# Raw expert weights one place up and on ScalarE's queue, a semaphore of its own for the convolution's constants

## The chip, the core and the metric

The kernel runs on one core of a Trainium2 chip. The metric is the device time of one execution in microseconds. TensorE, VectorE, ScalarE, GpSimd and SyncE each work through a program of their own and wait for one another by semaphores; SyncE only issues DMA transfers and waits.

## What is computed

Four rows of 512 tokens with 512 features go through a gated state-space layer and a gated mixture of experts:

```python
x = x + tanh(g_xattn) * ssm(ctx, z=layernorm(x), ...)   # projection 256 -> 512, causal convolution of 4 taps, SiLU,
                                                        # x_proj, softplus(dt), scan over 512 steps with 16 states
h = layernorm(x)
shared = (silu(h @ sh_gate.T) * (h @ sh_up.T)) @ sh_down.T          # 1408 wide
top 2 of 8 experts by softmax(h @ router.T)                         # each 352 wide
x = x + tanh(g_ffn) * (experts, weighted + sigmoid(h @ shared_gate.T) * shared)
```

## The kernel before, in words

**Blocks.** Each of the four rows is a block b = 0 to 3. The scan of a block is 32 steps (`SL`), each of one state pair and one of four tiles of 128 channels. VectorE scans, GpSimd multiplies the inputs (`inject`), ScalarE takes the decays' exponential, TensorE adds the products into `acc`. `scanning(bb)` is the scan of block bb with the shared MLP of block bb-1 beside it, `between(bb)` closes a block: residual, mean, variance, normalisation, router. In `between(3)` TensorE works through the 11 `down`s of block 2, with the mean, the variance, the router and four `turn`s (transposes of tokens) of block 3 among them. `closing()` is the shared MLP of block 3 alone: for each of CH = 11 chunks an `up` (24 matmuls of 512 columns in two PSUM banks, from the buffer `wup[c % 2]`) and a `down` (12 matmuls from `wdown[c % 2]`), in the order up(0), up(1), down(0), up(2), down(1), and so on. Weights are split in two float16 halves (high and low); the MLP's come ready split from DRAM (`up_split`, 512 KB a chunk, and `down_split`, 256 KB).

**Raw expert weights.** The 8 experts' weights come as float32 in 24 pieces, three an expert: two `x_up` of 704 KB and one `x_down` of 768 KB. ScalarE makes a piece's high half (`split_piece`, 1.4 to 1.5 us), VectorE its low half (`low_piece`, 1.6 to 1.8 us); both lie in `wall`, which is laid over `land`, the memory of the scan's buffers. Experts 0 to EARLY-1 (EARLY = 3) have their raw data in `land` one expert's place above their own (the place of expert e+1), the others in the two halves of `w32`, where piece j may be loaded only when piece j-2 has its low half. `arrived` waits for all three pieces of an early expert. All pieces are issued by SyncE, whose queue is served in the order of its program, and SyncE issues nothing while it waits. `beside_chunk` says how many pieces are split beside each chunk.

**Order on ScalarE in a closing chunk.** `both(c)` is the tanh of the gate half (`squash`, after the first 12 matmuls of `up(c)`) and the copy of the hidden rows' high half (`high`); the splits follow. On VectorE: `silu_gate`, `hidden`, `low`, then the low pieces. `down(c)` needs the low half of the hidden rows, `up(c+1)` the bank that `silu_gate(c)` frees.

**Token list.** After the routing of block 3 VectorE assigns places (`assign`), GpSimd issues 32 scatters into `list_dram` (L1695), waits for all, loads the list (L1698); VectorE turns it to float in chunk NP-1 = 7, TensorE transposes it, VectorE copies it to `listed` in chunk 8, GpSimd gathers tokens with it. Then 39 expert tiles run in a loop that TensorE bounds; its first step waits for all 24 pieces (`experts_lo`) and for `fin_ok` of the last block.

**Start.** SyncE issues the projection's weights, the context, then 16 constants on one semaphore `consts`. ScalarE and VectorE wait for all of them before anything else; `projected(0)` copies the projection's PSUM banks (tiles 2 and 3 need the banks of 0 and 1), `convolution(0)` runs four tiles on VectorE, `squash_conv` the tanh, `silu_u` follows, then `x_projection` on TensorE.

Of the kernel before, what the change touches and what calls it, by code (L numbers as in the profile page):

```python
# [65 lines left out]
EARLY = 3  # L66
# [44 lines left out]
def program(nc, x_nat, x_t, ctx_t, g_xattn, g_ffn, win_t, conv_w, conv_b, xproj_t, dt_t, dt_b, a_log, d_skip,  # L111
# [9 lines left out]
    with ExitStack() as ctx:  # L121
# [140 lines left out]
        names = """y_filled consts win_in const_dve const_act const_dve2 zeroed da_zero  # L262
# [21 lines left out]
        NCONST = 16 * 16  # L284
# [18 lines left out]

        def arrived(engine, j):

            if j // 3 < EARLY:
                engine.wait_ge(early_in[j // 3], 48)
            else:
                engine.wait_ge(raw_in[j % 2], 16 * (S_OF[j % 2] + (j - (3 * EARLY + (j - 3 * EARLY) % 2)) // 2 + 1))

# [15 lines left out]
        beside_chunk = [2, 3, 3, 3, 2, 2, 2, 2, 2, 2, 1]  # L326
        split_by = [sum(beside_chunk[:c + 1]) for c in range(CH)]
# [28 lines left out]
        def _(sp):  # L356
# [49 lines left out]
            def load_piece(j):  # L406
                e, src, cols, at, step, raw = piece(j)
                sp.dma_start(raw, src).then_inc(early_in[e] if e < EARLY else raw_in[j % 2], 16)

            def next_piece(j):  # L410
                sp.wait_ge(s["experts_lo"], j - 1)
                load_piece(j)
# [12 lines left out]
            load_ctx(0)  # L425
            for dst, src in (
                 (cw[:], conv_w), (cbias[:], conv_b), (xproj[:], xproj_t), (dtw[:], dt_t),
                (dtb[:], dt_b), (amat[:], a_log), (dhalf[:], d_skip), (rout[:], router_t), (ident[:], ident_in),
                (ident16[:], ident16_in), (tri[:], tri_in), (steps[:], steps_in), (index[:], index_in),
                (token[:], token_in),  # L430
                (gates[:, 0:1], bass.AP(g_xattn.tensor, 0, [[0, P], [1, 1]])),
                (gates[:, 1:2], bass.AP(g_ffn.tensor, 0, [[0, P], [1, 1]])),
            ):
                sp.dma_start(dst, src).then_inc(s["consts"], 16)
# [58 lines left out]
            def between(bb):  # L493
                b = bb - 1
                ahead = bb + 1 < B
                if ahead:
                    load_xn(bb + 1)
                else:
                    sp.wait_ge(s["prod_ready"], SL * B)
                for c in range(4, 7):  # L500
                    next_down(b, c)
                if ahead:
                    store_bc(bb + 1)
                    load_bc(bb + 1, 0)
# [13 lines left out]
            for j in range(AT_ONCE // 2, AT_ONCE):  # L518
                load_piece(j)

# [4 lines left out]
            store_base(b - 1)  # L525
            store_x16(b)
            for c in range(CH):
                g = CH * b + c
                if c + 2 < CH:
                    sp.wait_ge(s["u_ready"], g + 1)  # L530
                    load_up(c + 2)

                pieces = range(split_by[c - 1] + 2 if c else 0, split_by[c] + 2)
                pieces = [j for j in pieces if 3 * EARLY + 2 <= j < PIECES]
                for j in pieces[:1]:
                    next_piece(j)
                if c + 2 < CH:
                    sp.wait_ge(s["down_done"], g + 1)
                    load_down(b, c + 2)
                for j in pieces[1:]:  # L540
                    next_piece(j)
                if c == 0:
                    sp.wait_ge(s["base_out"], 16 * ET * b)
                    for j in range(AT_ONCE, 3 * EARLY + 2):
                        load_piece(j)
# [29 lines left out]
        def _(pe):  # L575
# [191 lines left out]
            def closing():  # L767
# [11 lines left out]
                for c in range(CH):  # L779
# [3 lines left out]
                    if c == CH - 4:  # L783
# [98 lines left out]
        def _(act):  # L882
# [141 lines left out]

            def split_piece(j):
# [4 lines left out]
                if e == E - 1:  # L1030
                    act.wait_ge(s["base_out"], 16 * ET * (B - 1))
# [22 lines left out]

            act.wait_ge(s["consts"], NCONST)
# [23 lines left out]
            def between(bb):  # L1079
# [51 lines left out]
            for t in range(ET):  # L1131
                rows_out(B - 1, t)
            router_exps(B - 1)
            both(0)
            both(1)

            act.wait_ge(s["lg_ok"], B)
            act.wait_ge(s["xl_ok"], ET * B)
            for c in range(CH):
                if c >= 2:  # L1140
                    both(c)
                for j in range(split_by[c] - beside_chunk[c], split_by[c]):
                    split_piece(j)
# [33 lines left out]
        def _(ve):  # L1177
# [328 lines left out]
            ve.memset(keep[:, :, 1:TT], 1.0)  # L1506
            ve.wait_ge(s["consts"], NCONST)
# [8 lines left out]
            convolution(0)  # L1516
# [21 lines left out]
            def between(bb):  # L1538
# [6 lines left out]
                centre(bb)  # L1545
                if ahead:
# [41 lines left out]
            route_choice(B - 1)  # L1588
            finish(B - 2)
            route_weights(B - 1)  # L1590

# [10 lines left out]
            for c in range(CH):  # L1602
                if c >= 2:
                    chunk(c)
                if c == NP - 1:
# [4 lines left out]
                if c == NP:  # L1610
# [170 lines left out]
```

## Time and profile before

| | us |
|---|---|
| median of 3 runs | 1211.83 (1209.8 to 1213.22) |
| the profiled execution | 1214.89 |
| its span, first to last instruction | 1213.1 |
| TensorE matmuls busy | 1007.3 (83%) |
| VectorE busy | 857.4 (71%) |
| ScalarE busy | 528.2 (44%) |
| GpSimd busy | 545.4 (45%) |
| DRAM read, written | 134.28 MB, 37.00 MB |

Moments are microseconds from the start of the span. L681 are the matmuls of `up`, L703 those of `down`, L591 the projection, L643 the router, L1032 `split_piece`, L1469 `low_piece`, L1391 `finish`. SPq is SyncE's queue of issues; the time beside an issue is what the issuing engine spent on it, the time to landing is counted from the issue to the end of the transfer.

### The profile page before, as it was taken

To read this page: it belongs to the slowest core of one execution; us is meant where nothing else is said; L and a number is where in the kernel's file an instruction comes from. 1 tells how busy PE (TensorE), PEld (TensorE's weight loads), DVE (VectorE), ACT (ScalarE), POOL (GpSimd) and SP (SyncE) were. 2 spreads that over 40 slices of the span, in tenths; PEclk is the share of its full clock that TensorE was granted. 3 is DMA by queue.
4 is the path that set the end of the run, shared out by engine and by line. 5 is a ranking of instruction groups with operands and counts; after the bars stand their busy time and mean duration, and the time that the engine had idled before them with its cause. 6 is when DMAs were issued, how large, how long until landed. Compare 5 with 4: busy or idle time off the path is not lost.

```text
span 1213.1 us, 13943 instructions
## 1 busy us (share of the span) xinstructions
PE 1007.3 (83%) x4476; PEld 488.9 (40%) x4477; DVE 857.4 (71%) x1129; ACT 528.2 (44%) x801; POOL 545.4 (45%) x283
## 2 busy tenths in 40 slices
PE   5455657799999998999999998984698999999960
PEld 1121212444443443444444443541244666666640
DVE  4899998889998789999689998164464333333353
ACT  3654435655444655443755443342334333433320
POOL 0276650477880358892167794137101111111255
PEclk7698888599999899999899999996899999999995
DMA  4445431352332454432354341486875222222368
GB/s 174 141 173 201 176 126 70 114 191 104 131 104 62 141 191 139 139 104 73 103 166 155 114 147 44 145 255 97 183 259 175 84 86 86 84 79 80 98 188 277
DMA packets 57711, 165.58 MB, mean 136 GB/s; under 512 B 8804, under 2 KB 9329, under 8 KB 56641
## 3 DMA queue, kind: packets, MB, share of 16 engines
q1 hardware_dynamic: 50928, 146.35, 37.0%
q0 software_dynamic: 6736, 18.66, 5.6%
q8 instruction: 24, 0.39, 0.1%
q14 instruction: 23, 0.18, 0.1%
HBM read 134.28 MB, written 37.00 MB: 141 GB/s over the span
## 4 chain that ended last, share of the span: by engine, by line
PE 58%; DVE 22%; issue 8%; DMA 5%; ACT 4%; POOL 2%; SPq 0%; DVEq 0%; POOLq 0%; ACTq 0%
PE ps_gu L681 12%; PE acc L805 12%; PE acc L622 9%; PE acc L703 8%; DVE land L1284 7%; PE ps_gu L830 6%; DVE land L1273 5%; DMA w<-x_up 2%; DMA wup<-up_split 2%; DVE land L1198 2%; PE ps_gu L591 2%; POOL land L1720 2%; PE ps L793 1%; PE ps L643 1%; DVE land L1294 1%
## 5 line engine op out<-in xcount | busy, mean ns | idle before, releaser
L1663 POOL TENSOR_TENSOR land<-land 128x1024 f32<-128x1024 f32 x124 | 377.2, 3048 | 214.1 <-DVE land L1258 103.5
L681 PE MATMUL ps_gu<-xh,wup 128*128 128x512 f16 x704 | 223.5, 386 | 50.3 <-DVE mbuf L1371 26.1
L1284 DVE TENSOR_TENSOR_SCAN land<-ps,land 128x512 f32<-128x512 f32 x192 | 227.1, 1210 | 0.4
L970 ACT ACTIVATE ps<-land,amat 128x512 f32<-128x512 f32 x192 | 132.5, 691 | 207.2 <-DVE land L1284 207.2
L622 PE MATMUL acc<-w,ident 128*128 128x512 f32 x384 | 184.5, 603 | 12.8 <-DVE w L1294 12.7
L805 PE MATMUL acc<-land,wup 128*128 x936 | 153.3, 314 | 0.0
L1705 POOL DMA_INDIRECT xst<-x_dram,listed x39 | 37.4, 959 | 244.9 <-PE ps L793 207.8
L681 PE MATMUL ps_gu<-xl,wup 128*128 128x512 f16 x352 | 136.2, 387 | 0.0
L681 PEld LDWEIGHTS ps_gu<-xh,wup 128*128 128x128 f16 x704 | 69.9, 99 | 161.9 <-issue 70.2
L622 PE MATMUL acc<-land,ident 128*128 128x512 f32 x128 | 76.5, 733 | 64.6 <-DVE land L1294 64.6
L1294 DVE TENSOR_TENSOR w<-land 128x1024 f32<-128x1024 f32 x96 | 117.5, 1224 | 5.5 <-PE acc L622 2.9
L622 PEld LDWEIGHTS acc<-w,ident 128*128 128x128 f32 x384 | 73.3, 193 | 85.0 <-issue 54.0
L805 PEld LDWEIGHTS acc<-land,wup 128*128 128x128 f16 x936 | 88.8, 98 | 41.1
L1492 DVE COPY wup<-ps 128x768 f16<-128x768 f16 x39 | 21.8, 558 | 106.0 <-PE ps L819 106.0
L830 PE MATMUL ps_gu<-land,wup 128*128 x351 | 82.1, 379 | 0.8 <-DVE wup L1492 0.8
L1675 POOL TENSOR_TENSOR xl<-land,xh 128x512 f16<-128x512 f32 x16 | 18.7, 1199 | 121.3 <-ACT xh L990 121.3
L622 PEld LDWEIGHTS acc<-land,ident 128*128 128x128 f32 x128 | 25.5, 221 | 115.3 <-DVE land L1294 95.3
L703 PE MATMUL acc<-wdown,land 128*128 128x512 f16 x252 | 63.3, 408 | 1.3 <-DVE land L1312 1.0
L1047 ACT ACTIVATE hhi<-mbuf 128x352 f16<-128x352 f32 x39 | 19.4, 497 | 88.8 <-DVE mbuf L1482 88.8
L1695 POOL DMA_INDIRECT list_dram<-token,pos x32 | 37.7, 1178 | 43.0 <-DVE past L1439 33.6
L681 PEld LDWEIGHTS ps_gu<-xl,wup 128*128 128x128 f16 x352 | 34.8, 99 | 49.0 <-issue 18.1
L830 PEld LDWEIGHTS ps_gu<-land,wup 128*128 128x128 f16 x351 | 34.3, 98 | 37.0 <-issue 0.9
(189 smaller groups left out, 1471.3 us busy)
## 6 DMA issues: line engine op xcount, KB each, us to landing
land<-bc_dram SPq DMA_DIRECT2D x32, 1024.0 KB, 5.4
wup<-up_split SPq DMA_DIRECT2D x44, 512.0 KB, 3.4
y_dram<-wdown SPq DMA_DIRECT2D x39, 256.0 KB, 2.0
w<-w_raw SPq DMA_DIRECT2D x11, 768.0 KB, 5.3
wdown<-down_split SPq DMA_DIRECT2D x32, 256.0 KB, 2.8
w<-x_up SPq DMA_DIRECT2D x10, 704.0 KB, 5.8
y_dram<-w_raw SPq DMA_DIRECT2D x24, 256.0 KB, 3.8
up_split<-wup SPq DMA_DIRECT2D x11, 512.0 KB, 2.6
```

The lines of the kernel that those rows point to most:

```text
L622: last = pe.matmul(acc[:, e, :], ident[:], slots[:, e % 2, n, :], start=False, stop=(n == 1 and u >= SL - ET), skip_group_check=True)
L681: last = pe.matmul(bank[:], wup[:, slot, at:at + P], rhs[:, k, :], start=(n == 0), stop=(n == UPS // 2 - 1), skip_group_check=True)
L703: last = pe.matmul(acc[:, m, :], lhs[:, P * m:P * (m + 1)], down_tile(slot, low), start=(c == 0 and n == 0), stop=(c == CH - 1 and n == 2) ...
L805: last = pe.matmul(bank, xgt[:, slot, (ET * xlow + k) * P:(ET * xlow + k + 1) * P], wall[:, bass.ds(e, 1), at:at + I_MOE].rearrange("p a b ...
L830: last = pe.matmul(ps_y[slot][:], ht[:, slot, (KH * hlow + k) * P:(KH * hlow + k + 1) * P], wall[:, bass.ds(e, 1), at:at + DI].rearrange(" ...
L970: act.activation(ps[n], delta[:, e, :], ACT.Exp, scale=amat[:, e, 2 * t + n:2 * t + n + 1])\
L1273: ve.tensor_tensor_scan(st[:, e % 2, :, :].rearrange("p n l -> p (n l)"), da_bank0[e % 2].rearrange("p n l -> p (n l)"), dbu[:, e % 2, :, ...
L1284: ve.tensor_tensor_scan(st[:, e % 2, n, :], ps[n], dbu[:, e % 2, n, :], 0.0, ALU.mult, ALU.add).then_inc(s["scan_n"], 1)
L1294: ve.tensor_tensor(slots[:, e % 2, :, :], st[:, e % 2, :, :], bc[:, t % 2, 2:4, :], ALU.mult)\
L1663: pool.tensor_tensor(dbu[:, e % 2, :, :], du[:, e:e + 1, :].broadcast_to([P, 2, L]), bc[:, t % 2, 0:2, :], ALU.mult).then_inc(s["dbu_ready ...
L1695: pool.indirect_dma_start(list_dram, rows(ap=pos[:, k, t:t + 1], axis=0), token[:, t:t + 1], None)\
L1705: pool.indirect_dma_start(xst[:, i % 2, :], None, x16_dram, rows(ap=listed[:, i:i + 1], axis=0))\
```

## The change

Four things, in the order of the program. (1) `conv_w` and `conv_b` get a semaphore `conv_in`, `consts` counts 14; ScalarE runs `projected(0)` first and VectorE `convolution(0)` before both wait for the other constants. (2) EARLY becomes 7: only expert 7 has its raw data in `w32`. (3) SyncE issues pieces 0 and 1 ahead of `next_down(4)` and 2 to 5 where it issued 0 to 2; all others are issued by ScalarE, in groups between its operations, each group behind waits for what lay in its place; piece 23 right before its split. Pieces 0 to 4 are split before the first chunk, 0 and 1 before `token_rstd` of the last block, and the chunks get 1, 2, ..., 2, 1, 1. In the closing SyncE issues MLP tiles and stores alone. (4) The list is turned, transposed and copied one chunk later.

```diff
-EARLY = 3
+EARLY = E - 1
-        NCONST = 16 * 16
+        NCONST = 16 * 14
+        def piece_sem(j):
+            return early_in[j // 3] if j // 3 < EARLY else raw_in[0]
...
             if j // 3 < EARLY:
                 engine.wait_ge(early_in[j // 3], 48)
             else:
-                engine.wait_ge(raw_in[j % 2], 16 * (S_OF[j % 2] + (j - (3 * EARLY + (j - 3 * EARLY) % 2)) // 2 + 1))
+                engine.wait_ge(raw_in[0], 16 * (S_OF[0] + (2 if j < PIECES - 1 else 3)))
...
-        beside_chunk = [2, 3, 3, 3, 2, 2, 2, 2, 2, 2, 1]
-        split_by = [sum(beside_chunk[:c + 1]) for c in range(CH)]
+        ahead_pieces = 5
+        beside_chunk = [1, 2, 2, 2, 2, 2, 2, 2, 2, 1, 1]
+        split_by = [ahead_pieces + sum(beside_chunk[:c + 1]) for c in range(CH)]
...
+            sp.dma_start(cw[:], conv_w).then_inc(s["conv_in"], 16)
+            sp.dma_start(cbias[:], conv_b).then_inc(s["conv_in"], 16)
...
                     sp.wait_ge(s["prod_ready"], SL * B)
+                    for j in range(2):
+                        load_piece(j)
                 for c in range(4, 7):
                     next_down(b, c)
...
-                    for j in range(AT_ONCE // 2):
+                    for j in range(2, AT_ONCE):
                         load_piece(j)
...
-            for j in range(AT_ONCE // 2, AT_ONCE):
-                load_piece(j)
-
             b = B - 1
             sp.wait_ge(s["down_done"], CH * b)
             load_down(b, 0)
             load_down(b, 1)
-            store_base(b - 1)
             store_x16(b)
             for c in range(CH):
                 g = CH * b + c
                 if c + 2 < CH:
                     sp.wait_ge(s["u_ready"], g + 1)
                     load_up(c + 2)
-
-                pieces = range(split_by[c - 1] + 2 if c else 0, split_by[c] + 2)
-                pieces = [j for j in pieces if 3 * EARLY + 2 <= j < PIECES]
-                for j in pieces[:1]:
-                    next_piece(j)
-                if c + 2 < CH:
-                    sp.wait_ge(s["down_done"], g + 1)
-                    load_down(b, c + 2)
-                for j in pieces[1:]:
-                    next_piece(j)
                 if c == 0:
-                    sp.wait_ge(s["base_out"], 16 * ET * b)
-                    for j in range(AT_ONCE, 3 * EARLY + 2):
-                        load_piece(j)
+                    store_base(b - 1)
+                elif c + 1 < CH:
+                    sp.wait_ge(s["down_done"], g)
+                    load_down(b, c + 1)
...
+            def load_piece(j):
+                e, src, cols, at, step, raw = piece(j)
+                if j == 3 * 2:
+                    act.wait_ge(s["down_done"], CH * (B - 2) + 8)
+                if j == 3 * 3:
+                    act.wait_ge(s["down_done"], CH * (B - 1))
+                    act.wait_ge(s["var_ok"], B)
+                if j == 3 * 4:
+                    act.wait_ge(s["x1_ps"], ET * B)
+                    act.wait_ge(s["yg"], ET * B)
+                if j == 3 * 5:
+                    act.wait_ge(s["lg_ok"], B)
+                    act.wait_ge(s["xl_ok"], ET * B)
+                if j == 3 * 6:
+                    act.wait_ge(s["base_out"], 16 * ET * (B - 1))
+                if j == PIECES - 1:
+                    act.wait_ge(s["experts_lo"], j - 1)
+                act.dma_start(raw, src).then_inc(piece_sem(j), 16)
...
+            projected(0, range(ET))
             act.wait_ge(s["consts"], NCONST)
...
-            act.wait_ge(s["const_dve2"], 3)
-            projected(0, range(ET))
             squash_conv(0, range(ET))
+            act.wait_ge(s["const_dve2"], 4)
...
                     squares(bb)
+                    split_piece(0)
+                    split_piece(1)
                     token_rstd(bb)
                     x_high(bb, range(ET))
+                    split_piece(2)
+                    split_piece(3)
...
-            for t in range(ET):
-                rows_out(B - 1, t)
+            rows_out(B - 1, 0)
             router_exps(B - 1)
+            rows_out(B - 1, 1)
+            for j in range(6, 9):
+                load_piece(j)
+            rows_out(B - 1, 2)
+            split_piece(4)
+            rows_out(B - 1, 3)
+            for j in range(9, 12):
+                load_piece(j)
             both(0)
+            for j in range(12, 18):
+                load_piece(j)
             both(1)
-            act.wait_ge(s["lg_ok"], B)
-            act.wait_ge(s["xl_ok"], ET * B)
             for c in range(CH):
                 if c >= 2:
                     both(c)
+                if c == 2:
+                    for j in range(18, PIECES - 1):
+                        load_piece(j)
                 for j in range(split_by[c] - beside_chunk[c], split_by[c]):
+                    if j == PIECES - 1:
+                        load_piece(j)
                     split_piece(j)
```

On VectorE, `ve.wait_ge(s["conv_in"], 32)` and `convolution(0)` go ahead of its wait for `consts`, `low_piece(0)` and `low_piece(1)` behind `centre` of the last block, 2 and 3 behind `route_choice(B - 1)`, 4 behind `route_weights(B - 1)`.

## Rows read from the trace of the kernel before

**Rows 1.** page, part 4: the chain that ended last, shares by engine.

```profile
PE 58%; DVE 22%; issue 8%; DMA 5%; ACT 4%; POOL 2%; SPq 0%; DVEq 0%; POOLq 0%; ACTq 0%
```

**Rows 2.** chain in order of time, closing MLP: start us, us, what.

```profile
794.45 5.34 PE ps_gu L681 x24
...
810.78 24.30 DMA wup<-up_split
...
845.73 5.18 PE ps_gu L681 x24
850.91 2.60 PE acc L703 x12
...
853.90 15.53 DMA w<-x_up
```

**Rows 3.** groups by line, 794.4 to 922.4: busy us, ns, idle, releasers.

```profile
L681 PE MATMUL ps_gu<-xh,wup 128*128 128x512 f16 x176 | 59.0, 409 | 33.0 <-DMA wup<-up_split 22.9 <-DVE mbuf L1371 8.8 <-issue 1.2
```

**Rows 4.** windows: length, busy us (count) of each engine, PEclk, DMA share, GB/s.

```profile
808.00:836.00 28.00, 8.56 (x39) 3.63 (x38) 15.90 (x13) 12.31 (x11) 22.28 (x19) 0.72 0.95 183
836.00:850.00 14.00, 14.00 (x56) 5.94 (x55) 5.18 (x17) 4.08 (x5) 10.96 (x11) 0.84 0.37 19
850.00:870.00 20.00, 13.13 (x53) 5.22 (x50) 6.82 (x6) 4.30 (x5) 3.89 (x4) 0.91 0.94 153
```

**Rows 5.** issues at 810.8, 846.1, 854.6, 884.4: count, KB, us to landing.

```profile
wup<-up_split SPq DMA_DIRECT2D x1, 512.0 KB, 24.3
...
wup<-up_split SPq DMA_DIRECT2D x1, 512.0 KB, 10.7
...
wup<-up_split SPq DMA_DIRECT2D x1, 512.0 KB, 16.1
...
wup<-up_split SPq DMA_DIRECT2D x1, 512.0 KB, 5.7
```

**Rows 6.** timelines, start: start us, us, what, count, [idle before, releaser].

```profile
6.06 6.18 PE L591 MATMUL ps_gu<-land 128*128 128x512 f32 x8 [6.06 <-DMA land<-ctx_t]
...
14.58 1.08 ACT L895 ACTIVATE land<-ps_gu 128x512 f32<-128x512 f32 x2 [0.58 <-issue]
...
15.29 0.55 DVE L1194 TENSOR_SCALAR land<-land,cw,cbias 128x512 f32<-128x512 f32 x1 [0.60 <-ACT land L895]
...
26.55 2.49 DVE L1211 SCALAR_TENSOR_TENSOR land<-land 128x512 f32<-128x512 f32 x4
```

**Rows 7.** timelines before the router, and the landing of the piece issued at 760.75.

```profile
758.38 1.28 ACT L982 ACT_TABLE_LOAD   x1
...
765.83 0.63 ACT L984 ACTIVATE mbuf<-mbuf 128x512 f32<-128x512 f32 x1
...
771.40 3.64 PE L643 MATMUL ps<-land 128*128 128x9 f32 x32
...
land<-x_up SPq DMA_DIRECT2D x1, 704.0 KB, 4.2
```

**Rows 8.** GpSimd's scatters (ns min/median/max, first, last start), list load.

```profile
L1695 POOL DMA_INDIRECT list_dram<-token,pos x32: 957/962/2139, 806.8 to 852.7; - x32
...
865.03 0.58 POOL L1698 DMA_DIRECT2D rows_i<-list_dram  x1 [11.11 <-DMA list_dram<-token,pos]
```

**Rows 9.** the last piece: landing, high half, low half, finish.

```profile
w<-x_down SPq DMA_DIRECT2D x1, 768.0 KB, 4.5
...
919.14 1.48 ACT L1032 ACTIVATE land<-w 128x1536 f16<-128x1536 f32 x1 [0.48 <-DMA w<-x_down]
...
920.65 1.76 DVE L1469 SCALAR_TENSOR_TENSOR land<-w,land 128x1536 f16<-128x1536 f32 x1 [1.27 <-ACT land L1032]
922.43 2.73 DVE L1391 SCALAR_TENSOR_TENSOR x1tok<-acc,sgt,x1tok 128x512 f32<-128x512 f32 x4
```

**Rows 10.** timeline of SyncE's issues: start us, us of the issuing engine, what, count.

```profile
760.75 0.91 SPq L408 DMA_DIRECT2D land<-x_up  x2
...
810.78 1.20 SPq L394 DMA_DIRECT2D wup<-up_split  x1
```

More of the change, by code:

```diff
@@ L260, in program @@
         ps = [ps_01[:, 0, :], ps_01[:, 1, :]]
-        names = """y_filled consts win_in const_dve const_act const_dve2 zeroed da_zero
+        names = """y_filled consts conv_in win_in const_dve const_act const_dve2 zeroed da_zero
             ctx_in xn_in xt_in bn_stats bn_aggr ln1 rstd_ok shift_ok z_ok tz_ok gate_ok inproj xp_ok conv tanh_u u_ok
@@ L407, in load_piece @@
                 e, src, cols, at, step, raw = piece(j)
-                sp.dma_start(raw, src).then_inc(early_in[e] if e < EARLY else raw_in[j % 2], 16)
-            def next_piece(j):
-                sp.wait_ge(s["experts_lo"], j - 1)
-                load_piece(j)
+                sp.dma_start(raw, src).then_inc(piece_sem(j), 16)
             def store_x16(bb):
@@ L425, in _ @@
             load_ctx(0)
+            sp.dma_start(cw[:], conv_w).then_inc(s["conv_in"], 16)
+            sp.dma_start(cbias[:], conv_b).then_inc(s["conv_in"], 16)
             for dst, src in (
-                 (cw[:], conv_w), (cbias[:], conv_b), (xproj[:], xproj_t), (dtw[:], dt_t),
+                (xproj[:], xproj_t), (dtw[:], dt_t),
                 (dtb[:], dt_b), (amat[:], a_log), (dhalf[:], d_skip), (rout[:], router_t), (ident[:], ident_in),
@@ L531, in _ @@
                     load_up(c + 2)
-                pieces = range(split_by[c - 1] + 2 if c else 0, split_by[c] + 2)
-                pieces = [j for j in pieces if 3 * EARLY + 2 <= j < PIECES]
-                for j in pieces[:1]:
-                    next_piece(j)
-                if c + 2 < CH:
-                    sp.wait_ge(s["down_done"], g + 1)
-                    load_down(b, c + 2)
-                for j in pieces[1:]:
-                    next_piece(j)
                 if c == 0:
-                    sp.wait_ge(s["base_out"], 16 * ET * b)
-                    for j in range(AT_ONCE, 3 * EARLY + 2):
-                        load_piece(j)
+                    store_base(b - 1)
+                elif c + 1 < CH:
+                    sp.wait_ge(s["down_done"], g)
+                    load_down(b, c + 1)
             def store_y(i, slot):
@@ L782, in closing @@
                     down(b, c)
-                    if c == CH - 4:
+                    if c == CH - 3:
                         pe.wait_ge(s["rows_ok"], 1)
@@ L1029, in split_piece @@
                     act.wait_ge(s["experts_lo"], 3 * e)
-                if e == E - 1:
-                    act.wait_ge(s["base_out"], 16 * ET * (B - 1))
                 act.activation(wall[:, e, at:at + cols], raw, ACT.Copy, scale=WS).then_inc(s["experts_hi"], 1)
@@ L1506, in _ @@
             ve.memset(keep[:, :, 1:TT], 1.0)
+            ve.wait_ge(s["conv_in"], 32)
+            convolution(0)
             ve.wait_ge(s["consts"], NCONST)
@@ L1515, in _ @@
             ve.wait_ge(s["const_dve2"], 4)
-            convolution(0)
             silu_u(0)
@@ L1545, in between @@
                 centre(bb)
+                if not ahead:
+                    low_piece(0)
+                    low_piece(1)
                 if ahead:
@@ L1588, in _ @@
             route_choice(B - 1)
+            low_piece(2)
+            low_piece(3)
             finish(B - 2)
             route_weights(B - 1)
+            low_piece(4)
             def chunk(c):
@@ L1604, in _ @@
                     chunk(c)
-                if c == NP - 1:
+                if c == NP:
                     ve.wait_ge(s["listed_in"], 16)
@@ L1609, in _ @@
                     sort_choices()
-                if c == NP:
+                if c == NP + 1:
                     ve.wait_ge(s["list_ps"], 1)
```

## Prediction

> **What bounds the kernel now.** Read the chain that ended last first: TensorE carries 58% of the span, VectorE 22%, transfers 5% [rows 1]. Then the same chain in order of time. Up to 794 us it alternates between VectorE scans and matmuls; the change touches it there in two places only. The closing MLP of block 3 (b = 3) begins at 794.45 and its last `down` ends at 922.4, where `finish` begins [rows 9]. A chunk is one `up` of 24 matmuls (5.18) and one `down` of 12 (2.60): 11 x 7.78 = 85.6 us of TensorE work in 128.0 us, so 42.4 us are excess [rows 2]. The chain puts them on a 24.30 us wait for a weight tile of the MLP and a 15.53 us wait for a raw expert piece [rows 2]. The group of `up` matmuls shows 33.0 us idle, 22.9 of it on `wup<-up_split` [rows 3]; the rest is smaller waits and matmuls at 1.2 GHz after a stall. After that come 39 expert tiles of about 6.3 us, which the change leaves alone.
>
> Why do the loads come late? The windows show SyncE's transfers at 183 GB/s with the DMA engines 0.95 busy from 808 to 836, at 19 GB/s from 836 to 850, and at 153 GB/s until 870 [rows 4]. Two things lie there. SyncE put five raw pieces (3.6 MB) ahead of the tile for chunk 3, on one queue: that tile landed 24.3 us after its issue. And GpSimd's 32 scatters of token numbers are issued from 806.8 to 853.6, and it waits 11.11 us more until the last has landed [rows 8]; beside them, with only a `down` tile ahead of it, an `up` tile took 10.7 us, with a piece also ahead 16.1, and after them 5.7 [rows 5].
>
> **The change, part by part.** All times are moments of the profile of before.
>
> 1. The start, **-4.5 us**. TensorE's first eight records (tiles 0 and 1 of the projection) run from 6.06 to 12.24, so tile 0 is done near 9.2 to 9.5 (four records of 0.77 to 0.85). ScalarE copies it only at 14.58, as it waits for 16 constants and does two small activations; VectorE's convolution starts at 15.29 and hands over to `silu_u` at 26.55 [rows 6]: 11.26 us for four tiles. Afterwards `projected(0)` comes first and the convolution waits for two small constants that are the third and fourth transfers issued. It starts near 10.1; tiles 1 to 3 arrive faster than 2.8 us each, so it ends near 21.4. Five small operations on constants now stand between it and `silu_u` (0.6 us), which starts at 22.0 instead of 26.55. All that follows to `x_projection` depends on it. A second table load on ScalarE would be hidden: its next result is wanted some 4 us later. Bounds: -3.5 to -5.2.
>
> 2. Pieces 0 and 1 are issued once the last product of the scan is there (about 746), but `arrived` asks for 48, all **three** pieces of expert 0, and piece 2 is issued behind `next_down(6)`, where before the first piece stood at 760.75; that one landed after 4.2 us [rows 7]. So `split_piece(0)`, which stands ahead of `token_rstd` on ScalarE, waits until about 765.1. Two splits of 2.64 us together, then table, Ln, table, Exp (as before 1.28 + 0.7 + 1.28 + 0.63): `rs_ok` near 771.6, where it was 766.46 [rows 7]. `normed` needs 3.5 us more, so the router starts at about 775.1 instead of 771.40 [rows 7]: TensorE has nothing queued ahead of it and waits **3.7 us**. Splits 2 and 3 then hold ScalarE on VectorE's `low_piece(2)` until after the router's choice; `rows_out(0)` leaves some 4 us later than it could, under two `down`s of 5.2 us. Split 4 before `rows_out(3)` adds 0.5 to 1. The closing therefore opens **+4.5 us** late (bounds +1, if piece 2 lands at once, to +8, if the clock falls to 1.2 GHz for some us in the gap).
>
> 3. The closing. SyncE issues `load_up(c+2)` as soon as `up(c)` is done, and nothing but MLP tiles, two stores of results and no wait on the expert weights stands before it. From the end of `up(c)` to the start of `up(c+2)` TensorE has 2.60 + 5.18 + 2.60 = 10.4 us of its own. Landing times: 5.7 us outside the scatters (hidden), 10.7 with light company (0.3 over), 16.1 with a piece ahead [rows 5]. If ScalarE's queue and SyncE's share the engines evenly, a 0.5 MB tile moves with about as many bytes of pieces, between these two rows: I take 14. The stall for each chunk is half of what is over (two tiles are in flight): (14 - 10.4)/2 = 1.8 us, plus about 1 us of slow clock, for 5 or 6 chunks under the 47 us of scatters: 15 us remain of 42.4, **-27**. Bounds: 3 us left (-39) and 28 left (-14). There is a floor: the list of tokens is a chain of its own, from 806.8 to 865.0 and the landing of a small load behind it, some 6 us [rows 8], and is read by VectorE in chunk 8; it moves with the opening and lets `down(10)` end no sooner than about 10 us behind it, 4 us behind the unstalled closing. The pieces themselves are issued two to four chunks before their split, so ScalarE should not wait for them; issuing costs it what it costs SyncE, 0.45 us each [rows 10], 2.7 us for six, before `squash(1)`, which waits for the token assignment on VectorE anyway.
>
> The Trainium skill speaks against this part: "DMA: Bandwidth & Descriptors", "Issuing engines are not separate DMA queues", says that transfers begun by different engines end on the same 16 DMA engines, and that spreading them saves only sequencer time. By that, nearly all of the 42.4 us would stay (the rival "shared anyway" below). Its section "Queues, rings and completion order" says the engines take turns between queues by packet, which is the even share I assume. No row of before shows two hardware queues at once.
>
> 4. The tail, **+4.0 us**. The last piece is issued in chunk 10 right before its split, about 1.4 us after `up(10)`. Before, it landed 4.5 us after its issue [rows 9]. Landing, split (1.48), low part (1.76), `finish` (2.73): 12.1 us after `up(10)`, where TensorE is done after 2 x 2.60 = 5.2. Before, `low_piece(23)` ended with the last `down`, and `finish` at 925.16, 2.9 us after it [rows 9]. Bounds +2 to +6.
>
> Moving the list's transposes one chunk later is free: the gathers still have 9 us before they are read. SyncE's base store moves behind one tile: free, as only piece 18 waits for it.
>
> **Sum**, against the profiled execution (1214.9 us, span 1213.1): -4.5 + 4.5 - 27 + 4 = -23, 1191.9. The median of the runs is 3.1 us lower. I predict 1191: the split between the last two places is below what is known.
>
> **Rivals.**
> - *Shared anyway* (0.13): the pieces' 7 MB, now issued earlier, take what SyncE gains; a tile lands after 24 to 27 us as at 811 [rows 5]. (25 - 10.4)/2 = 7.3 us a stall, four to five of them in 60 us: 35 us remain instead of 42.4; with +4, -3, about 1209. For it: DMA share 0.95 [rows 4]. Against: at 846 the queue was nearly empty and the rate was 19 GB/s, so bytes were not the limit there.
> - *All hidden* (0.12): a tile alone on its queue lands within 10.7 us even beside pieces; 4 us remain: -4.5 + 4.5 - 38 + 4, 1179.
> - *ScalarE held by its own queue* (0.11), **slower**: the sixth transfer in a row cost SyncE 1.20 us to issue [rows 10]. If a full queue holds the issuing engine until a piece drains (24.3 us for the six transfers up to the tile at 810.78, 4 us each), ScalarE, which also makes the tanh of each chunk, loses up to 8 us on pieces 12 to 17 and 20 on 18 to 22. It decides once more than about six pieces are outstanding. 15 + 28 = 43 us of excess plus 4: 1216, and with the pieces late as well up to 1222.
> - The forecast's case has 0.64.
>
> **How the numbers follow.** A measurement of this kernel can tell about 0.3%, 3.6 us. Faster than 1208: the forecast, all hidden, and half of "shared anyway": 0.81. Within 0.3%: the rest of that and the mild end of the held queue: 0.09. Slower: 0.10. The range, 1177 to 1209, takes in the bounds of part 3 with those of the others half compensating, and the edge of "shared anyway"; beyond it lie the held queue above and a little of "all hidden" below.
>
> **What would show it.** Right: `silu_u` near 22; an idle TensorE of 3 to 4 us before the router, with ScalarE waiting for `x_down` in `split_piece(0)`; `wup<-up_split` landing in 9 to 16 us until the scatters end, in 4 to 7 after; ScalarE waiting some 4 us for the last piece, and 7 to 8 us between the last `down` and the first expert matmul. Wrong: landings of 20 us or more (shared anyway), issue durations well above 1 us on ScalarE's queue (held), a split that waits for a piece in chunks 4 to 8, or VectorE waiting long for `listed_in`.

## The result and the profile after

The changed kernel takes 1225.4 us (median of 4 runs, 1220.7 to 1231.7) where the kernel before takes 1211.5: ratio 1.0096, 95% interval 1.0057 to 1.0135. Another 6 runs on another chip gave 1.0070 (1.0037 to 1.0104). 1191 was forecast, 1177 to 1209 as its range. The profiled execution took 1231.68, the slowest of the four; its span is 1229.9. One execution of the kernel before, beside experiments 6, 8 and 10, took 5406.6 us and stands in none of the ratios.

The page's part 4 for the changed kernel, chain shares by engine and then by line, answers to [rows 1]:

```profile
PE 58%; DVE 21%; issue 8%; DMA 7%; ACT 4%; POOL 2%; DVEq 0%; POOLq 0%; SPq 0%; ACTq 0%
PE ps_gu L673 13%; PE acc L797 11%; PE acc L614 9%; DVE land L1309 7%; PE acc L695 6%; PE ps_gu L822 6%; DVE land L1298 5%; DMA wup<-up_split 4%; PE ps_gu L583 2%; DVE land L1223 2%; PE ps L635 2%; POOL land L1752 2%; DVE land L1319 1%; PE ps L785 1%; PE ps_gu L599 1%
```

Transfers have risen from 5 to 7%, and 4% are MLP tiles alone. The chain in order of time (start us, us, what) shows where, and answers to [rows 2] and [rows 7]; L673 is now `up`, L695 `down`, L635 the router:

```profile
759.50 4.58 DMA land<-x_down
...
765.38 1.36 ACT land L1042
...
770.72 3.47 DVE land L1353 x4
...
774.23 7.00 PE ps L635 x32
...
793.60 9.25 DMA wdown<-down_split
...
809.85 5.34 PE ps_gu L673 x24
...
820.52 35.85 DMA wup<-up_split
...
864.45 18.70 DMA wup<-up_split
...
917.36 5.18 PE ps_gu L673 x24
...
931.42 4.56 DMA w<-x_down
936.00 1.49 ACT land L1042
```

Four transfers are waited for that the kernel before does not have in this form: piece 2 (759.50) ahead of the token rstd, the tile of `down(10)` of block 2 (793.60), the tile of chunk 3 (820.52), which takes 35.85 us instead of 24.30 [rows 2], and that of chunk 5 (864.45). TensorE's own waits in the closing are 6.2 us for the tile of chunk 2, 16.6 for that of chunk 3, 1.3 for VectorE and 6.9 for that of chunk 5, 31.1 in all; in the kernel before they are 19.4, 3.4, 6.7, 1.3 and 2.1, 33.0 in all. From 884 to the last chunk there is no wait of TensorE; what was gained there had been lost before.

The part up to the last scan differs by some 5 us between profiles in which its program is the same (746.0 before, 751.0 in experiment 6), so I compare lengths of stages inside one execution. "Between" is from TensorE's start on the last product of the last scan to the first `up` of the closing, "closing" from there to the end of the last `down`, "tail" from there to the second transpose of tokens; the 286.9 us behind it are the same in both. Each is a difference of two moments of TensorE's timeline:

| | last product at | between | closing | tail |
|---|---|---|---|---|
| before | 746.0 | 48.5 | 127.8 | 4.0 |
| after | 744.8 | 65.1 | 125.9 | 7.2 |
| after, again | 742.7 | 63.0 | 123.3 | 7.0 |

So -1.2, +16.6, -1.9 and +3.2 make the 16.8 us between the spans: the closing gained almost nothing, and the stage ahead of it lost nearly four times what I had allowed. The windows (length, busy us and count of each engine, granted clock, DMA share, GB/s) show the closing's limit, and answer to [rows 4]:

```profile
820.00:828.00 8.00, 3.08 (x15) 1.18 (x12) 6.00 (x11) 2.36 (x3) 4.91 (x4) 0.98 1.03 420
828.00:861.00 33.00, 15.10 (x47) 5.72 (x48) 5.23 (x5) 3.52 (x4) 25.19 (x26) 0.66 0.94 132
861.00:890.00 29.00, 20.74 (x80) 8.37 (x79) 15.72 (x25) 10.85 (x11) 4.15 (x4) 0.81 0.87 182
```

With the queues full the engines move 420 GB/s until the scatters (822 to 865) get going, then 132 GB/s at nearly the same DMA share. GpSimd's rows:

```profile
822.17 1.15 POOL L1727 DMA_INDIRECT list_dram<-token,pos  x1 [44.76 <-DVE past L1464]
...
863.64 1.66 POOL L1727 DMA_INDIRECT list_dram<-token,pos  x1 [0.30 <-issue]
880.97 0.58 POOL L1730 DMA_DIRECT2D rows_i<-list_dram  x1 [15.67 <-DMA list_dram<-token,pos]
```

### The profile page after: what moved, and what is told of

Read it like the earlier page. It is cut to its first block, busy times and chain, and to the rows that moved or that the text cites. A ratio compares the mean times of both kernels' runs of the same rounds, so it can differ in the third digit from the quotient of the medians.

```text
span 1229.9 us, 13955 instructions
## 1 busy us (share of the span) xinstructions
PE 1015.0 (83%) x4476; PEld 494.3 (40%) x4477; DVE 857.2 (70%) x1129; ACT 527.7 (43%) x801; POOL 540.5 (44%) x283
## 4 chain that ended last, share of the span: by engine, by line
PE 58%; DVE 21%; issue 8%; DMA 7%; ACT 4%; POOL 2%; DVEq 0%; POOLq 0%; SPq 0%; ACTq 0%
PE ps_gu L673 13%; PE acc L797 11%; PE acc L614 9%; DVE land L1309 7%; PE acc L695 6%; PE ps_gu L822 6%; DVE land L1298 5%; DMA wup<-up_split 4%; PE ps_gu L583 2%; DVE land L1223 2%; PE ps L635 2%; POOL land L1752 2%; DVE land L1319 1%; PE ps L785 1%; PE ps_gu L599 1%
## 5 line engine op out<-in xcount | busy, mean ns | idle before, releaser
L673 PE MATMUL ps_gu<-xh,wup 128*128 128x512 f16 x704 | 224.6, 388 | 49.5 <-DMA wup<-up_split 29.8
L1309 DVE TENSOR_TENSOR_SCAN land<-ps,land 128x512 f32<-128x512 f32 x192 | 226.9, 1209 | 0.4
L673 PE MATMUL ps_gu<-xl,wup 128*128 128x512 f16 x352 | 136.6, 388 | 0.0
L673 PEld LDWEIGHTS ps_gu<-xh,wup 128*128 128x128 f16 x704 | 70.1, 100 | 161.1 <-issue 63.5
L1707 POOL TENSOR_TENSOR xl<-land,xh 128x512 f16<-128x512 f32 x16 | 18.7, 1195 | 126.8 <-ACT xh L982 126.8
L695 PE MATMUL acc<-wdown,land 128*128 128x512 f16 x252 | 65.6, 419 | 7.0 <-DMA wdown<-down_split 5.9
L1494 DVE SCALAR_TENSOR_TENSOR land<-land 128x1408 f16<-128x1408 f32 (+1 forms) x21 | 34.5, 1666 | 42.1 <-ACT land L1042 42.1
L1057 ACT ACTIVATE hhi<-mbuf 128x352 f16<-128x352 f32 x39 | 19.4, 497 | 88.9 <-DVE mbuf L1507 88.9
L1727 POOL DMA_INDIRECT list_dram<-token,pos x32 | 33.7, 1052 | 54.2 <-DVE past L1464 44.8
L673 PEld LDWEIGHTS ps_gu<-xl,wup 128*128 128x128 f16 x352 | 35.0, 100 | 49.6 <-issue 18.8
```

The lines of the kernel that those rows point to most:

```text
L673: last = pe.matmul(bank[:], wup[:, slot, at:at + P], rhs[:, k, :], start=(n == 0), stop=(n == UPS // 2 - 1), skip_group_check=True)
L695: last = pe.matmul(acc[:, m, :], lhs[:, P * m:P * (m + 1)], down_tile(slot, low), start=(c == 0 and n == 0), stop=(c == CH - 1 and n == 2) ...
L1309: ve.tensor_tensor_scan(st[:, e % 2, n, :], ps[n], dbu[:, e % 2, n, :], 0.0, ALU.mult, ALU.add).then_inc(s["scan_n"], 1)
L1494: ve.scalar_tensor_tensor(out=wall[:, e, at + step:at + step + cols], in0=raw, scalar=WS, in1=wall[:, e, at:at + cols], op0=ALU.mult, op1= ...
```

## Experiments

My theory after the result: a transfer waits for all that was issued before it on **either** queue, and while the scatters run the engines move a third of their bytes; the change put a larger heap in front of the tiles just ahead of the scatters. The rivals are in the expectations.

The second half holds (experiments 5 and 6). The first is too strong, and rows of the changed kernel show what happens instead. From 820 to 828 each queue moved (packets, MB, share of the engines; q10 is ScalarE's queue, q1 SyncE's):

```profile
q10 hardware_dynamic: 441, 2.28, 68.7%
q1 hardware_dynamic: 443, 1.07, 33.8%
```

The two queues moved as many packets, and ScalarE's were twice as large (5.2 KB against 2.4 by these rows), so SyncE's queue got a third of the bytes; from 828 to 854, beside the scatters, it got 1.91 MB and ScalarE's 2.11. Ahead of the tile of chunk 3 stood, in its own queue, the rest of x16's store, the tile of chunk 2 and the stores of base. In the 35.85 us of its landing 2.9 MB moved on SyncE's queue, its own 0.5 among them, and 4.3 MB of pieces on ScalarE's, and it landed behind all that stood ahead of it on either queue. But a tile can pass pieces that were issued before it. Of the five issued from 854.8 to 859.9, the last two (858.8 and 859.9) landed at 884.4 and 888.4, and the tile of chunk 5, issued at 864.45, at 883.2:

```profile
w<-x_up ACTq DMA_DIRECT2D x2, 704.0 KB, 27.1
wup<-up_split SPq DMA_DIRECT2D x1, 512.0 KB, 18.7
```

So three things set a landing here: what stands ahead in the same queue, what the other queue moves meanwhile, and the rate, which the scatters cut.

**1. The start alone**, on the kernel before: `conv_in`, `projected(0)` and `convolution(0)` first.

```diff
+            projected(0, range(ET))
             act.wait_ge(s["consts"], NCONST)
...
+            ve.wait_ge(s["conv_in"], 32)
+            convolution(0)
             ve.wait_ge(s["consts"], NCONST)
```

> The kernel before with the first part of the change alone (semaphore conv_in, projection copied and convolution run before the wait for the other constants). In the changed kernel silu_u began 4.25 us earlier, the first scan 2.8 us, but the last product of the last scan only 1.2 us. Theory T1 (the gain is real but worn down, since TensorE reaches its first additions colder): first scan 2 to 3 us earlier, end of the kernel 1 to 2 us earlier, some 1210. Rival R1 (what was lost between the first scan and the last has another part of the change as its cause): 2.8 us or more to the end, 1208.5. Neither theory has this part slow the kernel.

Measured: ratio 0.9945 (0.9922 to 0.9969), 5.9 us faster by the medians (1209.96 against 1215.83 on this chip). The first scan starts at 48.95, in the changed kernel at 48.93, before at 51.74; in the eight other kernels with this start it lies between 46.7 and 49.0. The gain is there from the first scan on, 2.7 to 5.0 us. T1's 1 to 2 us at the end lie outside the interval (3.8 to 9.5 us), and R1's 2.8 or more inside it. Whether another part loses some of it before the last scan, as R1 has it, is not shown: the last product stands at 740.3 here and at 742.7 and 744.8 in the changed kernel, which is within what that stretch differs anyway. By the two ratios all other parts together cost about 1.5% (1.0096 / 0.9945).

**2. Piece 2 with pieces 0 and 1.**

```diff
-                    for j in range(2):
+                    for j in range(3):
                         load_piece(j)
...
-                    for j in range(2, AT_ONCE):
+                    for j in range(3, AT_ONCE):
```

> The changed kernel, but piece 2 issued with pieces 0 and 1, so that the split of piece 0 finds all three pieces of expert 0. Theory: the wait of 7.0 us on ScalarE ahead of the token rstd goes; the router starts some 3.9 us earlier and, with no gap before it, keeps TensorE's clock as the kernel before had it (the router's 32 matmuls in 3.6 us where the changed kernel has 7.0), so the fourth block's turn starts 7 us earlier; the end follows by 5 to 8 us. Rival (the closing MLP waits for transfers that come at a time of their own): the closing only waits longer by as much, and the end moves by less than 2 us.

Measured: ratio 1.0028 (1.0007 to 1.0049). "Between" falls from 63.0 to 56.2 us, closing 126.3. The router runs without a gap before it and in 3.63 us. The row of the changed kernel beside it shows the price of the gap:

```profile
774.23 7.00 PE L635 MATMUL ps<-land 128*128 128x9 f32 x32 [3.92 <-DVE land L1353]
```

The wait of 3.92 us costs 3.4 us more in the router behind it, as the window from 770 to 780 has the granted clock at 0.65, between 1.2 GHz (0.50) and 2.4 GHz (1.00), after TensorE had stood still from 770.31; in the kernel before these matmuls take 3.64 [rows 7]. The theory holds for the stage: 6.8 us. It reaches the end as far as the ratios tell (1.0028 against 1.0070, whose interval overlaps this one's a little, and against 1.0096, whose interval lies above it): 5 to 8 us, not the rival's under 2.

**3. The stores where they stood**: `store_base(b - 1)` ahead of `store_x16(b)`.

```diff
+            store_base(b - 1)
             store_x16(b)
...
-                if c == 0:
-                    store_base(b - 1)
-                elif c + 1 < CH:
+                if c and c + 1 < CH:
```

> The changed kernel with the four stores of base_dram back in front of the store of x16 and of the tile for chunk 2. In the changed kernel they stand between the tiles of chunks 2 and 3 on SyncE's queue and land 14 to 37.6 us after issue; the tile of chunk 3 lands after 35.8, and ScalarE waits for the last of them until 854.8 before it issues piece 18. Theory T3a (the stores in front of the tile cost most of its lateness): the tile of chunk 3 lands within 25 us, ScalarE's wait is gone, the kernel is 5 to 12 us faster. Rival T3b (all transfers take turns, and the sum of bytes decides): the tile still lands 30 us or more after issue, and the kernel changes by less than 3 us.

Measured: ratio 1.0086 (1.0050 to 1.0122), no gain. Three stores of base land after some 8 us and the fourth after 15.5, but the store of x16 behind them after 34.1, and the tile of chunk 2, next in the queue,

```profile
wup<-up_split SPq DMA_DIRECT2D x1, 512.0 KB, 34.3
```

so TensorE waits once for 26.5 us, one chunk earlier than before the edit; "between" 62.9, closing 122.9. The tile of chunk 3 still lands after 36 us, so T3b's landing and time hold: what stands in front in SyncE's own queue decides which tile is late, and moving it within the queue moves the wait along. ScalarE's 22.6 us wait in chunk 2 of the changed kernel, 16 of it for these stores, lies mostly inside TensorE's wait for the tile; behind it the tanh of chunk 3 comes late, and TensorE waits 1.3 us for what follows from it.

**4. Three pieces a chunk** in place of six and five.

```diff
             both(0)
-            for j in range(12, 18):
-                load_piece(j)
             both(1)
...
-                if c == 2:
-                    for j in range(18, PIECES - 1):
-                        load_piece(j)
+                for j in range(12 + 3 * (c - 1), min(15 + 3 * (c - 1), PIECES - 1)) if c else ():
+                    load_piece(j)
```

> The changed kernel, but ScalarE issues pieces 12 to 22 three at a time, behind both(c) of chunks 1 to 4, instead of six before chunk 1 and five in chunk 2. Theory (the heap of raw pieces in front of the MLP tiles is what makes these late): with 2.2 MB fewer in front the tile of chunk 3 lands 8 to 12 us sooner, the later tiles somewhat later, the kernel 5 to 10 us faster. Rival (the scatters of the token list set the landing times): the tiles of chunks 3 and 4 land as late as now, within 5 us, and the kernel changes by less than 3 us.

Measured: ratio 1.0041 (1.0009 to 1.0072). The tile of chunk 3:

```profile
wup<-up_split SPq DMA_DIRECT2D x1, 512.0 KB, 7.4
```

against 35.9 before the edit, some three times the fall I had expected. The six pieces no longer stand beside it, and it lands at 822.6, while the rate is still high (348 GB/s from 814 to 823, 153 from 828 to 863). The four tiles behind it land after 18.2, 23.6, 21.9 and 20.1 us and TensorE waits four times for 1.7 to 6.2 us: closing 113.5. Most of the late tile is moved to others. Of the 10 to 12 us by which the closing is shorter, the ratios show 3.5 to 7, with intervals that overlap the changed kernel's; the profiled execution, 1213.92, is 6.5 us below the median of this version.

**5 and 6. One scatter instead of 32**, in the changed kernel and in the kernel before.

```diff
-            for t in range(TT):
-                for k in range(2):
+            for t in range(1):
+                for k in range(1):
...
-            pool.wait_ge(s["scattered"], 16 * 2 * TT)
+            pool.wait_ge(s["scattered"], 16)
```

Both leave out 31 of the 32 scatters, so the experts work on wrong tokens.

> The changed kernel with one scatter of token numbers instead of 32; the list then holds zeros but for 128 entries, so the experts work on the wrong tokens, the amount of work is the same. Theory S (the scatters slow all transfers that run beside them): the tile of chunk 3 still has some 6 MB ahead of it or beside it, which take 15 to 17 us at 400 GB/s, and lands after 15 to 18 us instead of 36; the tiles of chunks 4 and 5 land within 8 us; the kernel is 15 to 25 us faster than the changed kernel. Rival Q (the heap alone makes the tiles late): the tile of chunk 3 lands after 25 us or more and the kernel gains less than 8 us.

> The kernel before with one scatter of token numbers instead of 32 (wrong tokens, same amount of work). In the changed kernel this took 26 us off. Theory (the scatters' cost grows with the raw bytes that lie in the queues beside them, and the changed kernel puts more there): here it takes less off, 12 to 20 us, and what remains of the closing's waits is for pieces in w32. Rival (the scatters cost both kernels the same): 26 us or more here too, some 1186.

Measured: the changed kernel goes from 1.0070 to 0.9869 (0.9828 to 0.9910), 26 us by the medians of one chip; the kernel before to 0.9842 (0.9771 to 0.9912), some 15 to 19 us. The stages show it more sharply: closing 123.3 to 95.6 us in the changed kernel, 127.8 to 109.0 in the one before. Window and tile of the changed kernel with one scatter:

```profile
815.00:823.00 8.00, 3.15 (x15) 1.24 (x13) 6.03 (x12) 2.29 (x3) 1.16 (x1) 1.00 1.02 417
823.00:856.00 33.00, 30.41 (x132) 13.14 (x133) 20.18 (x30) 14.33 (x15) 0.59 (x1) 0.95 0.78 292
```

```profile
wup<-up_split SPq DMA_DIRECT2D x1, 512.0 KB, 18.7
```

The same heap, but for the scatters the same program: 292 GB/s (and the engines 0.78 busy) where there were 132 at 0.94, and the tile of chunk 3 lands after 18.7 us. So about half of its 35.9 us is the scatters' and half remains without them. S's ranges (15 to 18 us for the tile, 15 to 25 for the kernel) are just exceeded, Q's are far off. The scatters cost the changed kernel 28 us of closing, the other 19. Between the two kernels the change shortens the closing by 13.4 us with one scatter and by 4.5 with 32. That more bytes beside them make the scatters dearer fits these numbers; it is not shown by itself, since the two kernels differ in more than bytes. The medians of whole kernels alone don't separate the two costs (their intervals overlap).

**7. One queue**: all pieces issued by SyncE, in the order of time of the two engines.

```diff
+                if not ahead:
+                    sp.wait_ge(s["x16_ok"], ET * b + ET + 1)
+                    for j in range(6, 9):
+                        load_piece(j)
                 next_down(b, CH - 1)
...
+                if c == 2:
+                    for j in range(18, PIECES - 1):
+                        load_piece(j)
```

> The changed kernel with all pieces issued by SyncE, at the same points of time and in the order in which the two engines issued them (6 to 8 ahead of next_down(10), 9 to 11 ahead of the store of x16, 12 to 17 behind the stores of base, 18 to 22 in chunk 2, 23 after the last high half). Theory U (which queue a transfer stands in matters little, the sum of what was issued before it sets its landing): the tile of chunk 3 lands 33 to 39 us after issue and the kernel stays within 0.4% of the changed one. Rival V (two queues share evenly, and the second one lets the tile pass part of the heap): with one queue it lands 5 us or more later, and the kernel is 0.5% or more slower.

Measured: ratio 1.0179 (1.0143 to 1.0215), 1.1% slower than the changed kernel, yet not with the tile that V names: that of chunk 3 lands 33.5 us after issue, 38.3 in the changed kernel on the same chip. SyncE's timeline (start, us spent on the issues) and the landing of the tile issued at 862.33, that of chunk 5, show where the time goes:

```profile
827.80 0.32 SPq L399 DMA_DIRECT2D wup<-up_split  x1
830.39 0.32 SPq L404 DMA_DIRECT2D wdown<-down_split  x1
830.76 1.80 SPq L429 DMA_DIRECT2D land<-x_up  x2
832.60 4.61 SPq L429 DMA_DIRECT2D land<-x_down  x1
837.25 6.30 SPq L429 DMA_DIRECT2D w<-x_up  x2
862.33 0.33 SPq L399 DMA_DIRECT2D wup<-up_split  x1
...
wup<-up_split SPq DMA_DIRECT2D x1, 512.0 KB, 28.8
```

The tile of chunk 5 stands behind all of pieces 18 to 22 (the last of them lands at 889.5) and lands after 28.8 us; in the changed kernel on the same chip it takes 16.1 and passes two of them. TensorE waits 25.1 us for the tile of chunk 3 and 18.5 for that of chunk 5, where the changed kernel has 22.6 and 3.8. So U is right on the landing of the tile of chunk 3 and wrong on the kernel's time, and V's mechanism shows one heap later: a second queue lets a tile pass part of what was issued before it. With the queue full an issue also holds the engine, for 0.7 to 4.8 us each in chunk 2. That is not the reason for the loss: SyncE is done with them at 843.5, and issues the tile of chunk 5 at 862.33, when `up(3)` ends; only the tile of chunk 3 is issued late, by some 2 us.

**8. The tile of `down(10)` first**: pieces 6 to 8 one row later.

```diff
             rows_out(B - 1, 1)
+            rows_out(B - 1, 2)
             for j in range(6, 9):
                 load_piece(j)
-            rows_out(B - 1, 2)
             split_piece(4)
```

> The changed kernel with pieces 6 to 8 issued behind rows_out(2) instead of rows_out(1), so that they come behind next_down(10) on the DMA engines. Theory: the tile of down(10) lands after 3 us instead of 8, the wait of 4.9 us before it is gone and the closing opens 4 to 5 us earlier. Whether the kernel's end moves with it is open: by 3 us or more if the closing's waits are counted from its own start (the heap is issued by its own engine's progress), by under 1.5 us if they end at a time of their own.

Measured: ratio 1.0008 (0.9985 to 1.0031) against 1.0070 and 1.0096: this one edit takes back most of the loss. "Between" is 55.8 instead of 63.0, and the tile lands

```profile
wdown<-down_split SPq DMA_DIRECT2D x1, 256.0 KB, 2.7
```

after issue, 9.2 in the changed kernel. The wait for it (4.9 us) goes, and the 12 matmuls behind the wait take 2.6 us again and not 4.7. Closing 123.2, as in the changed kernel (123.3): what is lost ahead of the closing is lost to the end. The pieces and the scatters are issued by the progress of engines that move with it, which would explain that; no run takes it apart.

**9 and 10. Pieces in the idle stretches.** The first version issues 0 to 5 behind the last product, 6 and 7 behind `next_down(6)`, 12, 13, 16, 19 behind the token rstd, 17 and 18 behind the first rows, 8 before `down(10)`, the rest one at a time but for 15 and 20, 23 at the end of chunk 9; the base stores stand where they stood, and one split moves from chunk 2 to chunk 9. The second differs in 9 to 11, 14 and 15:

```diff
-            load_piece(9)
+            for j in (9, 10, 11):
+                load_piece(j)
             both(0)
-            load_piece(10)
+            for j in (14, 15):
+                load_piece(j)
             both(1)
-            load_piece(11)
```

> A version made to beat both. The start of the changed kernel; the stores of base where they stood before; pieces 0 to 5 together after the last product, 6 and 7 behind next_down(6), 12, 13, 16 and 19 behind the token rstd and 17 and 18 behind the first rows (the profiles show the DMA engines nearly idle from 770 to 790), 8 in front of the last down of block 2, 9 to 11, 14, 15, 20, 21, 22 one or two at a time in the closing, 23 at the end of chunk 9. Only some 6 MB are then left for the closing instead of 12.6. If the heap in front of the MLP tiles is the cause, the closing takes 95 to 105 us instead of 126 and the kernel is 25 to 35 us faster than before, some 1183. If the scatters alone set the landing, the tiles take some 11 us and the closing 95 us or so as well; if turns between the queues do it, the closing stays over 110 us and the kernel near 1200.

> The version that beat both (1192.7), with pieces 9 to 11 issued together behind the last rows and 14 and 15 behind chunk 0, so that 3.7 MB more have moved at 400 GB/s before the first scatter; only 20, 21 and 22 are left for the time of the scatters. If bytes beside the scatters are what costs, the tiles of chunks 4 to 6 land within 15 us instead of 13 to 26, and the kernel is 4 to 10 us faster than that version, some 1186. If the tile of chunk 2 comes too late behind 2.2 MB and the stores, TensorE waits 3 us or more for it at chunk 2 and the gain is lost.

Measured: 1192.7 us, ratio 0.9839 (0.9805 to 0.9873), and 1190.3 us, ratio 0.9783 (0.9716 to 0.9849). Both beat both kernels; between them nothing is settled. Stages: between 49.7 and 49.5, closing 107.4 and 107.1, tail 4.0 in both. The first fell short of my 95 to 105 us and stays under the 110 that turns between the queues alone were to give: with only six pieces issued beside the scatters (802.7 to 838.1) the tiles of chunks 4 to 7 still land after 11 to 26 us, for in that window

```profile
802.00:848.00 46.00, 34.77 (x145) 14.53 (x144) 27.21 (x36) 18.73 (x19) 36.79 (x31) 0.92 0.95 142
```

142 GB/s are moved at a DMA share of 0.95. In the second the tiles of chunks 4 to 6 land after 7 to 12 us as expected, but the tile of chunk 2, behind 2.2 MB of pieces and 2 MB of stores and with 1.5 MB of pieces following at once, lands after 18.3 and TensorE waits 10.5 us for it: the second case of the expectation, the gain is given back. Both versions change several things at once, so they show that the heap can be placed better, not which part is worth what.

## Why the prediction was wrong

1. *The start, -4.5.* Right in mechanism and near in size. `silu_u` began at 22.30 (22.0 forecast). `x_projection` then took 6.51 us where before it took 5.71, behind an idle TensorE of 7.13 us where it had been 5.42, and the first scan starts 2.8 us earlier in the profile, up to 5.0 in others.

2. *The opening, +4.5; measured +16.6 (14.5 in the second profile).* Three terms. The wait of the router was forecast at 3.7 and is 3.92. Its clock was put into the bound, not into the sum: 3.4 us in the router, 1.1 more in the matmuls behind it. And one term was **missing**: I followed the pieces issued at 791 to their splits, but not past `next_down(10)`, issued 2.6 us later on the other queue. Its tile landed after 9.2 us; TensorE waited 5.9 us (4.9 in the second profile), and the 12 matmuls behind the wait took 4.9 instead of 2.6. Experiment 8 prices it at 7.2 us of the stage. The sum of this part should have asked of every group of pieces which tile is issued next, on any queue.

3. *The closing, -27; measured -1.9.* This is the step that failed. I let a tile on SyncE's queue move with "about as many bytes of pieces" as its own, and took 14 us for its landing. The five tiles of chunks 2 to 6 landed after 14.0, 35.9, 26.2, 18.7 and 14.6 us. Put into my own formula, half of what is over 10.4 us, these give 28.7 us of stalls, an estimate from these landings; TensorE's waits were 31.1, and with 9.2 us of slower matmuls they make the 40.3 us of excess. So the formula held and the landing was the mis-sized term, for three reasons. In its own queue the tile of chunk 3 had the tile of chunk 2 and the stores of x16 and base ahead of it, where I had counted nothing (some 2 MB, an estimate from the 2.9 MB that this queue moved meanwhile). On the other queue 4.3 MB of pieces moved meanwhile, not 0.5: at the full rate the queues shared evenly by packets, and ScalarE's were twice as large. And beside the scatters the rate was 132 GB/s; with one scatter the tile landed after 18.7 us. The Trainium skill, "DMA: Bandwidth & Descriptors", section "Issuing engines are not separate DMA queues", had said that transfers of different engines end on the same 16 engines and that a second issuer saves only sequencer time. Experiment 7 agrees for the tile of chunk 3 (33.5 against 38.3 us) and not for that of chunk 5 (28.8 against 16.1), which the second queue let pass two pieces. The rival "shared anyway" had the nearer excess (35 us; measured 40.3), and its sign was seen, landings of 20 us or more, but I gave it 0.13 and added it to an opening that missed 12 us, so it too came out at 1209. My argument against it, that at 846 the rate was 19 GB/s and so bytes were not the limit [rows 4], read the row wrongly: beside scatters the engines moved 132 to 142 GB/s when full, and an emptier queue was slow as well.

4. *The base store, "free".* It landed up to 37.6 us after issue and held ScalarE's issue of piece 18 for 16 us. Moving it back gains nothing (experiment 3), as it only trades places with other stores and tiles of the same queue; that the stores as a whole are free is not shown.

5. *The tail, +4.0.* Measured 3.2 (7.2 against 4.0), with the landing at 4.56 us: right.

6. *"ScalarE held by its own queue".* Its issues took up to 1.96 us each (2.55 in the second profile), 6.3 us for pieces 18 to 22, at the end of a wait that ScalarE had anyway; with that wait they made the tanh of chunk 3 late, for which TensorE waits 1.3 us. On SyncE, in experiment 7, single issues took up to 4.82 us and held no tile back by more than some 2 us.

7. *The arithmetic at the end.* 1191.9 less 3.1 us for the median is 1188.8; the forecast says 1191. Measured is 1225.4, beyond its range either way.

## What to carry to other kernels

A transfer that an engine will soon wait for must be traced against everything that is issued shortly before it on any queue. Count what stands ahead in its own queue, stores too; add what the other queue moves meanwhile, which at the full rate had as many packets here and, as they were larger, more bytes. A second queue let a tile pass two pieces of five in one place here, and none of six in another. Bulk loads that are not urgent belong into stretches where the DMA engines are idle, small enough in front of each urgent tile, and off the time of small scattered writes. Where the engine that bounds a stage waits a few us, add what its clock gives away in the matmuls behind the wait.

## What the runs showed of the hardware

32 scatters of 128 words of 4 bytes, 16 KB in all, brought two full queues from 420 to 132 GB/s for 33 us while the DMA share stayed at 0.94; with one scatter 33 us at the same place moved 292 at a share of 0.78. Ahead of the scatters, with both queues full, SyncE's moved 443 packets and 1.07 MB in 8 us and ScalarE's 441 packets and 2.28 MB. An issue on SyncE's queue took 0.32 to 0.45 us with room and up to 4.82 with 6 to 7 MB outstanding, an estimate from the issues of experiment 7 that had not landed. A gap of 3.92 us before 32 small matmuls made them 7.00 us long instead of 3.64; so it was, within 0.2 us, in all seven profiles with such a gap, and in none of the six without one.
